# Moving the normalising, four block transposes and the edge scaling within one iteration

**Profiler page.** One profiled execution on the slowest core, in us unless ns is written; L12 is line 12 of the kernel. 1 busy time (PEld: TensorE's weight loads), 2 busy tenths in 40 slices (PEclk: granted clock), 3 DMA queues, 4 the chain that ended last, 5 costly groups with the idle time before them and its releaser, 6 DMA issues.

```text
span 1222.4 us, 19511 instructions
## 1 busy us (share of the span) xinstructions
PE 1161.8 (95%) x5817; PEld 959.3 (78%) x5817; DVE 916.6 (75%) x1785; ACT 455.1 (37%) x802; POOL 519.1 (42%) x1016
## 2 busy tenths in 40 slices
PE   9979899999999999999999999999999999999994
PEld 8868787777878788777778888778877888788883
DVE  5565876876768777877787787778778777768977
ACT  5323143433234433244443333444323344433333
POOL 1132434535434535434545543454444444444422
PEclk9989899999989999999999999999999999999997
DMA  9116354444553445453445455444545534462233
GB/s 250 29 15 124 52 127 77 106 123 116 99 115 68 123 124 120 95 128 79 102 121 129 90 125 119 82 107 122 129 96 119 124 84 103 119 129 69 80 95 138
DMA packets 164604, 129.88 MB, mean 106 GB/s; under 512 B 56160, under 2 KB 121824, under 8 KB 164576
## 3 DMA queue, kind: packets, MB, share of 16 engines
q1 hardware_dynamic: 105440, 100.16, 29.2%
q10 hardware_dynamic: 59136, 29.37, 16.8%
HBM read 95.75 MB, written 33.74 MB: 106 GB/s over the span
## 4 chain that ended last, share of the span: by engine, by line
issue 31%; DMA 25%; POOL 20%; DVE 9%; PE 9%; ACT 3%; POOLq 2%; SPq 1%; DVEq 0%; ACTq 0%
DMA coef_dram<-coef 12%; DMA wl_raw<-coef_dram 9%; PE ring L330 5%; POOL xt_lo L1086 4%; DMA scale_dram<-row_scale 3%; POOL ln_root L1043 3%; DVE t_lo L681 2%; POOL ln_root L1045 2%; POOL ln_root L1041 2%; POOL ln_root L1047 2%; POOL edges L1066 2%; DVE degree L846 2%; DVE xt_whole L690 1%; ACT t_hi L526 1%; ACT wo_raw L604 1%
## 5 line engine op out<-in xcount | busy, mean ns | idle before, releaser
L330 PE MATMUL ring<-xt_hi,u_hi 128*128 128x512 f32 x640 | 254.3, 397 | 15.5 <-DVE t_lo L681 15.1
L1086 POOL TENSOR_TENSOR xt_lo<-xt_whole,xt_hi 128x512 fp32r<-128x512 f32 x128 | 161.5, 1296 | 238.4 <-ACT xt_hi L526 238.4
L681 DVE TENSOR_TENSOR t_lo<-ring,t_hi 128x512 fp32r<-128x512 f32 x256 | 169.1, 671 | 123.7 <-ACT t_hi L526 123.5
L330 PE MATMUL ring<-xt_lo,u_hi 128*128 128x512 f32 x640 | 251.0, 392 | 0.0
L330 PE MATMUL ring<-xt_hi,u_lo 128*128 128x512 f32 x640 | 250.8, 392 | 0.0
L349 PE MATMUL ring<-wvo_hi,xt_hi 128*128 128x512 f32 x512 | 205.8, 402 | 0.0
L351 PE MATMUL ring<-wvo_hi,xt_lo 128*128 128x512 f32 x512 | 199.8, 390 | 0.0
L350 PE MATMUL ring<-wvo_lo,xt_hi 128*128 128x512 f32 x512 | 199.5, 390 | 0.0
L526 ACT ACTIVATE t_hi<-ring 128x512 fp32r<-128x512 f32 x256 | 151.4, 591 | 112.1 <-PE ring L330 109.4
L526 ACT ACTIVATE v_hi<-ring 128x512 fp32r<-128x512 f32 x128 | 76.5, 598 | 252.1 <-PE ring L351 252.0
L330 PEld LDWEIGHTS ring<-xt_hi,u_hi 128*128 128x128 f32 x640 | 121.2, 189 | 52.1 <-DVE t_lo L681 27.4
(11 more groups left out here) (137 smaller groups left out, 1993.6 us busy)
## 6 DMA issues: line engine op xcount, KB each, us to landing
x_blocks<-in_x ACTq DMA_DIRECT2D x112, 256.0 KB, 12.4
wo_raw<-in_x SPq DMA_DIRECT2D x64, 256.0 KB, 7.7
wv_raw<-in_x SPq DMA_DIRECT2D x64, 256.0 KB, 7.5
out_y<-wo_raw SPq DMA_DIRECT2D x64, 256.0 KB, 2.7
out_y<-wv_raw SPq DMA_DIRECT2D x64, 256.0 KB, 2.3
wl_raw<-coef_dram SPq DMA_DIRECT2D x31, 512.0 KB, 8.2
wg_raw<-scale_dram SPq DMA_DIRECT2D x31, 256.0 KB, 4.3
x_blocks<-in_x SPq DMA_DIRECT2D x16, 256.0 KB, 10.1
```

The costliest lines, as they stand in the source:

```text
L330: last = nc.tensor.matmul(out, lhsT, rhs, start=(n == 0), stop=(n == len(pairs) - 1))
L681: return nc.vector.tensor_tensor(out, whole, hi.bitcast(F32), ALU.subtract)
L1086: nc.gpsimd.tensor_tensor(xt_lo[parity][:, :, b], xt_whole[b][:], xt_hi[parity][:, :, b].bitcast(F32), ALU.subtract).then_inc(xt_lo_made, 1)
```

**Old kernel.**

| | before |
|---|---|
| time, median of three | 1230.53 us |
| profiled execution: its time / its span | 1224.53 us / 1222.4 us |
| mean granted TensorE clock | 0.983 |
| TensorE matmul busy | 1161.8 us, 95% |
| VectorE busy | 916.6 us, 75% |
| ScalarE busy | 455.1 us, 37% |
| GpSimd busy | 519.1 us, 42% |

**Task.**

```python
z_l = x @ W_lang.T;  z_g = x @ W_grav.T;  v = x @ W_V.T
A_l = maximum(zn @ zn.T, 0) * not_eye            # zn: rows of z_l at length 1
A_g = exp(-d2 / (2 * sigma * sigma)) * not_eye   # d2: squared distances of rows of z_g
K = w_l * rows_to_1(A_l * adj) + (1 - w_l) * rows_to_1(A_g * adj)
y = layernorm(x + (K @ v) @ W_O.T)
```

**Modification.** On ScalarE the four normalisings, which stood before and between the first three high parts of T, now stand behind high parts 1, 2, 3 and 5 (the split of K stays behind high part 1). On VectorE the four block transposes, which stood behind low parts 1, 2, 5 and 6 of T, now stand in front of the first low part. On GpSimd the edges are scaled by two instructions, one for each kind of edge, and the two waits for the result count accordingly.

```diff
--- before.py
+++ after.py
@@ -624,20 +624,12 @@
                 split_v(g, parity, 2)
                 exp_g(g)
                 split_v(g, parity, 3)
-                if before == 2:
-                    normalise(g - DEPTH, parity, 0)
-                    normalise(g - DEPTH, parity, 1)
-                split_t(g + 1, 0)
-                if before == 2:
-                    normalise(g - DEPTH, parity, 2)
-                split_t(g + 1, 1)
-                if before:
-                    split_k(g - 1)
-                split_t(g + 1, 2)
-                if before == 2:
-                    normalise(g - DEPTH, parity, 3)
-                for t in range(C - 1, NT):
+                for t in range(NT):
                     split_t(g + 1, t)
+                    if t == 1 and before:
+                        split_k(g - 1)
+                    if t in (1, 2, 3, 5) and before == 2:
+                        normalise(g - DEPTH, parity, {1: 0, 2: 1, 3: 2, 5: 3}[t])
                 if ahead:
                     act.wait_ge(v_made, GB * (g + 1))
                     for b in range(GB):
@@ -856,7 +848,7 @@
                 nc.vector.tensor_tensor(coef[:, 2], coef[:, 1], mix[:], ALU.mult).then_inc(coef_made, 1)
 
             def sum_k(g):
-                dve.wait_ge(scaled_made, g + 1)
+                dve.wait_ge(scaled_made, 2 * (g + 1))
                 nc.vector.tensor_tensor(kt_whole[:], edges_t[:, 0], edges_t[:, 1], ALU.add).then_inc(kt_made, 1)
 
             def scale_last(g):
@@ -868,7 +860,7 @@
             def sum_k_last(g):
 
                 dve.wait_ge(scaled_l_made, 1)
-                dve.wait_ge(scaled_made, g + 1)
+                dve.wait_ge(scaled_made, 2 * g + 1)
                 nc.vector.tensor_tensor(kt_whole[:], edges[:, 0], edges[:, 1], ALU.add).then_inc(kt_made, 1)
 
             def split_k(g, last=False):
@@ -938,16 +930,15 @@
                 split_v(g, parity, 3)
                 edges_lt(g, before)
                 edges_gt(g)
-                turned = 0
+                if ahead:
+                    for b in range(GB):
+                        turn_x(g + AHEAD, parity, b)
                 for t in range(NT):
                     split_t(g + 1, t)
                     if t == 1 and before:
                         split_k(g - 1)
                     if t == 3:
                         coefficients(g)
-                    if t in (1, 2, 5, 6) and ahead:
-                        turn_x(g + AHEAD, parity, turned)
-                        turned += 1
 
             def last_iteration(g, parity):
                 slot = parity
@@ -1071,9 +1062,11 @@
                                         ALU.mult).then_inc(s_scaled_made, 1)
 
             def scale_edges(g):
-                pool.wait_ge(edges_t_made, 2 * (g + 1))
                 pool.wait_ge(coef_loaded, 16 * (g + 1))
-                nc.gpsimd.tensor_tensor(edges_t, edges_t, coef_rows, ALU.mult).then_inc(scaled_made, 1)
+                for a in range(A):
+                    pool.wait_ge(edges_t_made, 2 * g + a + 1)
+                    nc.gpsimd.tensor_tensor(edges_t[:, a], edges_t[:, a], coef_rows[:, a], ALU.mult)\
+                        .then_inc(scaled_made, 1)
 
             def scale_last(g):
```

**Effect.** The kernel now needs 4.0% less time.

| | before | after |
|---|---|---|
| time, median of four | 1230.1 us (1226.36 to 1233.31) | 1180.68 us (1177.87 to 1182.1) |
| profiled execution: time / span | 1224.53 / 1222.4 us | 1180.17 / 1178.4 us |
| mean granted TensorE clock | 0.983 | 0.988 |
| TensorE waits for low parts of T | 28.9 us in 58 waits | 12.5 us in 11 waits |
| mean iteration | 36.15 us | 34.52 us |

The changed kernel takes 0.9596 of the time of before (95% interval 0.9564 to 0.9629), 49.4 us less. The mean iteration is read from the first residual sum of each group on VectorE: before, 28 iterations from 129.19 to 1141.34 us; after, 28 from 131.31 to 1097.74 us.

A forecast was written before the change was run, and what follows sets the result against it. TensorE was taken to bound the steady stage, 95% busy; 0.5 us at the fifth projection and 1.5 us at the aggregates, about 2.0 us in 29 or so iterations, gave 58 us: 1172 us, between 1160 and 1198.

The forecast's parts named there:

- the fifth projection: On TensorE, the projection matmul that needs the first low part of T; claimed to start about 0.5 us late.
- the aggregates: Twelve TensorE matmuls after the last projection; could be issued by 605.4, first gram starts 606.91: 1.5 us lost.
- the transposes in front of the last low parts: On VectorE, a 0.69 us block transpose before each of the last two low parts, just where the aggregates wait.
- a few tenths: What some iterations were expected to keep of the loss, since the slack is short.
- some 0.7 us: Slack claimed after the change: first low part ends near 594.4, this long before TensorE can use it.
- the way to a slower kernel: Late coefficients delay edges; four transposes push back the first low part; TensorE waits about 1 us longer: 1260 us; slower 0.04.
- The coefficients: Claimed to come earlier too, but with their DMA held back by a store behind the last normalising.
- The halves: Halving the edge scaling was claimed to bring almost nothing, as the sum needs both halves.

**Why the prediction came out as it did.**

**Direction and time.** 1172 us were forecast, between 1160 and 1198; 1180.68 us were measured. The sum of the prediction was 58 us, the gain 49.4 us.

**The main cause.** Before, ScalarE waited for the layernorm factors (3.71 us in one iteration) and normalised before it took the first high part of T, so VectorE stood 3.80 us and did all later work of the iteration with a backlog; TensorE then waited at the fifth projection and at the aggregates. With the normalising moved alone, and the transposes and the edge scaling left as they were, the kernel took 0.9618 of the time of before, against 0.9596 for the whole change and 0.9629 for both moves without the halves: within their intervals (0.9532 to 0.9705, 0.9564 to 0.9629, 0.9572 to 0.9687) the same. With it alone TensorE's waits for low parts fell from 28.9 to 2.4 us. That is the cause of the measured gain.

**Where TensorE loses time.** The prediction named two places, the fifth projection and the aggregates, and about 2.0 us an iteration. Right in both places: the mean iteration took 36.15 us before the change and an undisturbed one takes 33.9 us, so 2.25 us were to be had.

**What makes the aggregates wait.** This step failed: the prediction gave each of the two waits its own cause, and blamed the transposes in front of the last low parts for the 1.5 us at the aggregates. With the normalising moved alone those transposes stayed in place, one directly before the last low part, and the aggregates started without a gap. With the transposes moved alone the same wait vanished as well, as 2.4 us less work lay behind the pause, and the kernel took 0.974. What both waits have in common is VectorE's late start on the low parts: in one iteration each, it began the first of them 6.55 us after the first projection matmul before the change and 3.55 us after it with the normalising moved alone, and that move cleared both waits. Either move is enough for the part at the aggregates; only the wait at the fifth projection needs ScalarE's. So the two losses add up, but what the two moves gain doesn't.

**The size.** The term that was mis-sized is what stays lost: the prediction allowed "a few tenths" in some iterations and put nothing into its sum. Measured, the mean iteration of the changed kernel was 34.52 us, 0.62 us above the undisturbed one, up to 2.8 us in single iterations: 28 times 0.62 is 17 us. The slack was smaller than thought. The first low part was to end some 0.7 us before TensorE needs it; in an undisturbed iteration it ended 0.14 us before (574.06 us, the fifth projection starting at 574.20). VectorE came to the transposes 3.60 us after the first projection matmul, where it had been free 2.74 us after it before the change, as it had just stood 1.79 us for the scaled edges. What the prediction named as the way to a slower kernel, late coefficients with four transposes behind them, is what took them in part of the iterations: one had the sum of the edges 4.48 us late and the fifth projection waiting 2.41 us. On another chip, moving the transposes behind the first low part took 4.0 us off the changed kernel, and TensorE's waits for low parts of T fell from 7.6 to 2.5 us. What the other iterations lost was not tested one by one.

**The coefficients.** The prediction expected them earlier but held back by a store. They came later, measured against TensorE: in one iteration of each kernel their transfer was issued 4.44 us before the next iteration's first gram in the kernel before and 3.60 us before it in the changed one (602.47 against 606.91; 580.19 against 583.79). The iteration shrank and the trip through DRAM did not (from the issue to the start of GpSimd's scaling it took 19.1 us before and 19.2 us after, in the median of 31 trips), so it ends later in the next iteration. In this iteration of the changed kernel the store was no hindrance: its last part was issued by 579.64 us, and the coefficients were finished at 580.17 us. What held them was the row-scaled edges from GpSimd, which VectorE now comes to too early, here by 1.45 us: its waits for them before the row sums rose from 7.9 us in 3 to 39.7 us in 25.

**The halves.** Scaling the edges by two instructions instead of one was forecast to bring almost nothing. Alone it made the kernel 0.6% slower, and together with both moves its effect can't be told from 0. The reason for the 0.6% stays open.

**What to carry to other kernels.**

Where an engine stands idle and is later found late, look for the cause at the idle time, not at the last instruction in front of the waiting one; one move upstream can clear two waits, and the gains of two moves that clear the same backlog must not be added. Work that depends on a slow outside chain (here a trip through DRAM) should not be put ahead of work that another engine needs at once: put the independent, urgent instruction first. When an iteration is made shorter, ask which latencies don't shrink with it, since their slack is spent first.

**What the runs showed of the hardware.**

The idle time shown for TensorE understates a wait. At 595.63 us before the change 0.33 us of idle time are shown, but that matmul starts 0.5 us later than the rhythm of 0.227 us from start to start allows, and the next one starts 0.34 us after it instead of 0.227 us.

Around the end of some long stalls of TensorE the granted clock fell to the lower of its two levels, 0.5 or 1.2 GHz, for a while. Before the change a stall of 2.10 us that ended at 193.27 us and one of 2.72 us that ended at 341.30 us came with 3.4 and 6.8 us at 0.5, from 193.9 and 340.7 us on; at half speed 6.8 us cost up to 3.4 us more. In the changed kernel two stalls of 2.41 us (to 331.48 and 471.41 us) left the clock at 1.00. So a stall can cost more than its own length, but does not always.

The transfer of the coefficients to DRAM, 1024 values that go out transposed, took about 10 us with other transfers in flight: in the changed kernel it was issued at 440.82 us, and the read back, which waits for its landing alone, at 450.67 us. No run told the small pieces from the other transfers as the reason.

VectorE and GpSimd got in each other's way. Before the change an instruction of VectorE with two inputs in SBUF (the masked scores) took 2.65 us where it started at 621.16 us, 0.29 us after GpSimd's scaling of 2.40 us, and 0.68 us in the median of its 31 instances. It ended 0.54 us after the scaling, as if it had been held until then. All eight instances that started while the scaling ran, by 0.08 us or more, took 2.18 to 2.87 us, and the other 23 took 0.67 or 0.68 us. The Trainium skill, "SBUF — State Buffer", section "Who interferes with whom", says that a VectorE instruction with two inputs in SBUF contends with a GpSimd instruction that reads SBUF, as its second input comes through a read interface that the two engines share, and that the shared ports are an exclusive lock; the trace agrees with that.
